# The neighbour product kept as a high and a low part from the projection loop on

**Profiler page.** One profiled execution on the slowest core, in us unless ns is written; L12 is line 12 of the kernel. 1 busy time (PEld: TensorE's weight loads), 2 busy tenths in 40 slices (PEclk: granted clock), 3 DMA queues, 4 the chain that ended last, 5 costly groups with the idle time before them and its releaser, 6 DMA issues.

```text
span 1405.2 us, 34540 instructions
## 1 busy us (share of the span) xinstructions
PE 1304.9 (93%) x9990; PEld 1176.2 (84%) x9990; DVE 1140.2 (81%) x4228; ACT 688.8 (49%) x1533; POOL 476.6 (34%) x687
## 2 busy tenths in 40 slices
PE   1999999998987999999999999999999999985995
PEld 0888888887766999999999999999999999974773
DVE  5999999998999778777888888888877778863773
ACT  1566666664343444444444444444444444432773
POOL 4233333333786022222222222222222222222775
PEclk9999999999897999999999999999999999985997
DMA  9300000000328200000000000000000000043651
GB/s 221 59 22 22 20 20 22 22 22 23 102 90 232 73 9 8 7 7 7 7 7 8 7 7 7 7 7 13 10 7 7 7 7 7 8 128 100 192 174 39
DMA packets 61982, 61.46 MB, mean 44 GB/s; under 512 B 22626, under 2 KB 56378, under 8 KB 61749
## 3 DMA queue, kind: packets, MB, share of 16 engines
q1 hardware_dynamic: 41702, 39.47, 11.2%
q0 software_dynamic: 12736, 19.80, 4.7%
q10 hardware_dynamic: 7504, 1.74, 0.6%
HBM read 30.97 MB, written 34.04 MB: 46 GB/s over the span
## 4 chain that ended last, share of the span: by engine, by line
PE 85%; DVE 9%; issue 3%; DMA 1%; POOL 1%; DVEq 0%; ACT 0%; POOLq 0%; ACTq 0%
PE ps L910 22%; PE ps L911 22%; PE ps L823 12%; PE ps L900 10%; PE ps L806 6%; PE ps L1037 3%; PE ps L1046 3%; PE ps L1027 2%; PE ps L846 2%; DVE x_sb L1287 1%; DVE den L1215 1%; DVE oht L1257 1%; DMA dst_i<-in_dst 1%; DVE ohs L1258 1%; PE ps L816 1%
## 5 line engine op out<-in xcount | busy, mean ns | idle before, releaser
L910 PE MATMUL ps<-y_hi,cnt_T 128*126 128x258 f32 x2600 | 702.8, 303 | 16.3 <-DVE y_lo L1244 9.5
L911 PE MATMUL ps<-y_lo,cnt_T 128*126 128x256 f32 x2600 | 648.9, 282 | 0.0
L730 ACT CAST cnt_T<-ps 128x512 fp32r<-128x512 f32 x650 | 379.5, 588 | 442.4 <-PE ps L900 439.5
L910 PEld LDWEIGHTS ps<-y_hi,cnt_T 128*126 128x126 f32 x2600 | 489.9, 188 | 26.2 <-DVE y_lo L1244 9.8
L911 PEld LDWEIGHTS ps<-y_lo,cnt_T 128*126 128x126 f32 x2600 | 489.5, 188 | 0.0
L1258 DVE TENSOR_SCALAR ohs<-iota_b,cols 128x256 bf16<-128x256 bf16 x1300 | 386.5, 298 | 0.0
L1257 DVE TENSOR_SCALAR oht<-iota_b,cols 128x128 bf16<-128x128 bf16 x1300 | 340.3, 262 | 7.5 <-PE ps L900 1.7
L900 PE MATMUL ps<-ohs,oht 128*128 128x256 bf16 x1300 | 251.2, 278 | 4.2 <-DVE ohs L1258 4.2
L568 POOL TENSOR_SCALAR fve<-x_sb 125x1 f32<-125x1 f32 x50 | 13.9, 277 | 343.2 <-DVE x_sb L1302 343.2
L900 PEld LDWEIGHTS ps<-ohs,oht 128*128 128x128 bf16 x1300 | 79.8, 98 | 33.7 <-DVE ohs L1258 5.0
L1282 DVE TENSOR_SCALAR cm<-ps 125x2 f32<-125x2 f32 x25 | 4.0, 159 | 125.2 <-PE ps L911 125.2
(11 more groups left out here) (195 smaller groups left out, 2102.6 us busy)
## 6 DMA issues: line engine op xcount, KB each, us to landing
tokens_in<-nobody SPq DMA_DIRECT2D x2, 5200.0 KB, 31.3
xs<-tokens_in SPq DMA_DIRECT2D x40, 260.0 KB, 2.9
y_table<-yz SPq DMA_DIRECT2D x50, 125.0 KB
x_sb<-in_x SPq DMA_DIRECT2D x1, 4928.0 KB
y_raw<-in_w SPq DMA_DIRECT2D x1, 2088.1 KB
y_raw<-in_w SPq DMA_DIRECT2D x1, 2048.0 KB
out<-ys,xs POOLq DMA_INDIRECT x80, 2.5
y_raw<-y_table,window_ix POOLq DMA_INDIRECT x52, 2.7
```

Source lines behind the costliest of these rows:

```text
L730: act.copy(cnt_T[par][:].rearrange("p t h n -> p (t h n)"), ps[:, par, :]).then_inc(a_cn, 1)
L910: pe.matmul(ps[0:NB + 1, 2 + h, 0:D + 2], w, y_hi[:, g, :], start=(first and t == 0), stop=False)
L911: mm = pe.matmul(ps[0:NB + 1, 2 + h, 0:D], w, y_lo[:, g, :], start=False, stop=(last and t == 1))
```

**Starting point.**

| what | before |
|---|---|
| median of 3 runs | 1404.48 us (1401.56 to 1410.31) |
| the profiled execution | 1407.03 us, span 1405.2 us |
| TensorE busy | 1304.9 us (93%) |
| VectorE busy | 1140.2 us (81%) |
| ScalarE busy | 688.8 us (49%) |
| GpSimd busy | 476.6 us (34%) |
| chain that ended last, share of TensorE | 85% |

**Computes.**

```python
xn = _layernorm(x)
agg  = segment_sum(xn[nbr], dst)            # dst and nbr are the edges' two ends
mean = agg / max(cnt, 1)
gnn  = xn @ W1.T + b1 + mean @ W2.T + b2
x = x + gnn + mix(xn)                       # mix: linear attention, 8 heads
x = x + experts(_layernorm(x))              # argmax router, relu(relu(x W1 + b1) W2 + b2)
```

**Patch.** In the projection loop ScalarE, besides copying the product out of PSUM, copies its neighbour half once more, rounded to the matmul format, as the high part; GpSimd subtracts that from the copy to get the low part. The table in DRAM holds both (2 KB a row, low first), and a gather brings both. TensorE reads the two parts from the gathered window. Nothing is split in block 0, and the copies and subtracts there are gone. The gathered windows now overlap buffers of the attention, so the gathers from window 25 on wait for the attention's groups. The weights of the experts come to lie in the windows' memory, and the second load of them starts earlier in the last block. The second path is changed likewise.

```diff
-    y_table = nc.dram_tensor("y_table", [N, D], F32).ap()
+    y_table = nc.dram_tensor("y_table", [N, 2 * D], F32).ap()
...
-        y_raw = routing.enter_context(nc.sbuf_tensor("y_raw", [128, NG, D], F32))[:]
+        yy = rt("yy", [128, NG, YW], F32R)
...
             def store_y(s, par):
-                sp.wait_ge(a_y, s + 1)
-                sp.dma_start(y_v[:, bass.ds(s, 1), :], yz[:, par:par + 1, 0:D]).then_inc(y_out[par], 16)
+                sp.wait_ge(a_hi, s + 1)
+                sp.wait_ge(p_lo, s + 1)
+                sp.dma_start(y_v[:, bass.ds(s, 1), :], yt[:, par:par + 1, :].bitcast(F32)).then_inc(y_out[par], 16)
...
-                sp.wait_ge(pe_d, NI * QP)
+                sp.wait_ge(pe_d, (NI - 1) * QP + (W1_AT * YW + 2 * NE * H) // (2 * YW) + 1)
             sp.dma_start(w1_sb, w1).then_inc(s_ew, 16)
...
+            def low(s, par):
+                gp.wait_ge(a_y, s + 1)
+                gp.wait_ge(a_hi, s + 1)
+                gp.tensor_tensor(yt[:, par, 0:D], yz[:, par, 0:D], yt[:, par, D:2 * D].bitcast(F32), ALU.subtract).then_inc(p_lo, 1)
...
-            run_mixed(gp, [(AHEAD, NS, of_pair(root1)), (AHEAD + 4, NS, add_root), (AHEAD + 4, NS, add_exponents)], AHEAD + 7,
+            run_mixed(gp, [(AHEAD, NS, of_pair(root1)), (AHEAD + 4, NS, add_root), (AHEAD + 4, NS, low), (AHEAD + 4, NS, add_exponents)], AHEAD + 7,
...
-                gp.indirect_dma_start(y_raw[:, g, :], None, y_table,
+                gp.indirect_dma_start(yy[:, g, 0:2 * D], None, y_table,
...
+                gp.memset(yy[:, 0:FREE, 2 * D:YW].bitcast(F32), 1.0).then_inc(p_one, 1)
                 for g in range(NG):
+                    if g >= FREE:
+                        gp.wait_ge(v_qs, min(-(-((g + 1) * YW - NG * D) // (2 * D)), G))
                     window(g)
+                gp.memset(yy[:, FREE:NG, 2 * D:YW].bitcast(F32), 1.0).then_inc(p_one, 1)
...
-            with gp.If(fast == 1):
-                gp.wait_ge(v_qs, G)
-                gp.memset(y_hi[:, :, D:D + 2].bitcast(F32), 1.0).then_inc(p_one, 1)
-                for w in range(NG):
-                    if w % SHARE:
-                        gp.wait_ge(a_hi, w + 1)
-                        gp.tensor_tensor(y_lo[:, w, :], y_raw[:, w, :], y_hi[:, w, 0:D].bitcast(F32), ALU.subtract).then_inc(p_lo, 1)
...
                 wait(act, v_base, s - 1)
+                wait(act, p_lo, s - 1)
+                act.copy(yz[:, par], ps[0:NB, 4 + par, :]).then_inc(a_y, 1)
                 if isinstance(s, int):
                     wait(act, y_out[par], s // 2 * 16)
                 else:
                     act.wait_ge(y_out[par], (s - par) * 8)
-                act.copy(yz[:, par], ps[0:NB, 4 + par, :]).then_inc(a_y, 1)
+                act.copy(yt[:, par, D:2 * D], ps[0:NB, 4 + par, 0:D]).then_inc(a_hi, 1)
...
-            def high(w):
-
-                if w % WL == 0:
-                    act.wait_ge(w_in[w // WL], 16 * min(WL, NG - w))
-                act.copy(y_hi[:, w, 0:D], y_raw[:, w, :]).then_inc(a_hi, 1)
...
+                wait(pe, a_hi, s - 1)
                 wait(pe, a_y, s - 1)
                 project(ps[0:NB, 4 + par, :], par, wyz_h, wyz_l).then_inc(pe_yz, 1)
...
-                        pe.matmul(ps[0:NB + 1, 2 + h, 0:D + 2], w, y_hi[:, g, :], start=(first and t == 0), stop=False)
-                        mm = pe.matmul(ps[0:NB + 1, 2 + h, 0:D], w, y_lo[:, g, :], start=False, stop=(last and t == 1))
+                        pe.matmul(ps[0:NB + 1, 2 + h, 0:D + 2], w, yy[:, g, D:YW], start=(first and t == 0), stop=False)
+                        mm = pe.matmul(ps[0:NB + 1, 2 + h, 0:D], w, yy[:, g, 0:D], start=False, stop=(last and t == 1))
...
-                        mine = (2 * q + 1) // SHARE + 1
-                        pe.wait_ge(v_lo, mine)
-                        pe.wait_ge(p_lo, 2 * q + 2 - mine)
+                        for k in range(2 * q // WL, (2 * q + 1) // WL + 1):
+                            pe.wait_ge(w_in[k], 16 * min(WL, NG - k * WL))
                         if q == 0:
                             pe.wait_ge(p_one, 1)
+                        if q == FREE // 2:
+                            pe.wait_ge(p_one, 2)
...
-            def low(w):
-
-                v.wait_ge(a_hi, w + 1)
-                v.tensor_tensor(y_lo[:, w, :], y_raw[:, w, :], y_hi[:, w, 0:D].bitcast(F32), ALU.subtract).then_inc(v_lo, 1)
...
-                    for w in (2 * q, 2 * q + 1):
-                        if w % SHARE == 0:
-                            low(w)
```

More of the change, by code:

```diff
@@ L27 @@
 TWICE = NG * GE - E
-W1_AT = -(-NE * (D + 1) // D)
+YW = 2 * D + 2
+W1_AT = -(-NE * (D + 1) // YW)
+FREE = 25
 PG = 80
@@ L36 @@
 WL = 5
-LEAD = 5
-SHARE = 4
 BEHIND = 2736
@@ L186, in gps_layer @@
         hm0 = rt("hm0", [128, 128])
+        yt = rt("yt", [NB, 2, 2 * D], F32R)
         routing.close()
-        y_raw = routing.enter_context(nc.sbuf_tensor("y_raw", [128, NG, D], F32))[:]
+        yy = rt("yy", [128, NG, YW], F32R)
         routing.close()
-        y_lo = sb("y_lo", [128, NG, D], F32R)[:]
+        w2_sb = rt("w2_sb", [128, NE, D + 1])[0:H + 1]
+        w1_sb = rt("w1_sb", [128, 2, NE, H])
+        routing.close()
+        grow = rt("grow", [128, UN, YW])
+        routing.close()
+        sb("first_windows", [128, NG * D])
         phase = ExitStack()
@@ L227, in gps_layer @@
         phase.close()
-        y_hi = pb("y_hi", [128, NG, D + 2], F32R)
+        pb("last_windows", [128, NG * (D + 2)])
         cnt_T = [pb(f"cnt_T{k}", [128, 2, 2, 128], F32R) for k in range(2)]
@@ L236, in gps_layer @@
         phase.close()
-        flat = y_raw.rearrange("p g d -> p (g d)")
-        w2_sb = flat[0:H + 1, 0:NE * (D + 1)].rearrange("p (e d) -> p e d", d=D + 1)
-        w1_sb = flat[:, W1_AT * D:W1_AT * D + 2 * NE * H].rearrange("p (c e h) -> p c e h", c=2, h=H)
         xs = pb("xs", [128, XB, 2, XR])
@@ L288, in gps_layer @@
         ixb = pb("ixb", [128, 2, UN // 2], U32)
-        grow = pb("grow", [128, UN, D + 1])
         oneh = pb("oneh", [128, 2, PASS * NB])
@@ L331, in gps_layer @@
             "r_oh", "r_pre", "pe_rk", "r_prod", "r_r", "r_ohr", "v_val", "pe_rt", "a_rv", "r_ready"))
-        p_lo, a_hi, v_lo, v_o, pe_a, a_cn, pe_d, v_cm, v_cr, v_ev, x1_ready = (sem(n) for n in (
-            "p_lo", "a_hi", "v_lo", "v_o", "pe_a", "a_cn", "pe_d", "v_cm", "v_cr", "v_ev", "x1_ready"))
+        p_lo, a_hi, v_o, pe_a, a_cn, pe_d, v_cm, v_cr, v_ev, x1_ready = (sem(n) for n in (
+            "p_lo", "a_hi", "v_o", "pe_a", "a_cn", "pe_d", "v_cm", "v_cr", "v_ev", "x1_ready"))
         v_cols = sem("v_cols")
@@ L530, in _ @@
                 gp.memset(dst2[:], 0).then_inc(s_c, 1)
-                gp.memset(grow[:], 1.0).then_inc(s_c, 1)
+                gp.memset(grow[:, :, 2 * D:YW], 1.0).then_inc(s_c, 1)
                 gp.iota(nodes[:], [[1, PASS], [NS, NB]], base=0, channel_multiplier=0,
@@ L550, in gather @@
                             gp.sem_inc(alone_gp, 1)
-                            gp.indirect_dma_start(grow[:, kk, 0:D], None, y_table,
+                            gp.indirect_dma_start(grow[:, kk, 0:2 * D], None, y_table,
                                                   bass.IndirectOffsetOnAxis(ap=ixb[:, hf, k:k + 1], axis=0)
@@ L707, in keep_turned @@
                 act.copy(qsT[:, par].rearrange("p c n -> p (c n)"), ps[:, 2 + par, 0:500]).then_inc(a_qt, 1)
-            def high(w):
-                if w % WL == 0:
-                    act.wait_ge(w_in[w // WL], 16 * min(WL, NG - w))
-                act.copy(y_hi[:, w, 0:D], y_raw[:, w, :]).then_inc(a_hi, 1)
             act.wait_ge(r_fit, 1)
             fast = act.value_load(fits[0:1, 0:1], min_val=0, max_val=1)
[L717 to L724, removed]
+            run(act, G, [(0, keep_turned)], peel=8)
             def counts(n, par):
@@ L739, in _ @@
                 for q in range(QP):
-                    for w in range(2 * (G - LEAD + q), min(2 * (G - LEAD + q) + 2, NG)):
-                        high(w)
                     counts(q, q % 2)
@@ L993, in edges @@
                     for c in range(PASS):
-                        mm = pe.matmul(ps[0:NB, c, 0:D + 1], oneh[:, k % 2, c * NB:(c + 1) * NB], grow[:, k, :],
-                                       start=(first and k == 0), stop=(last and k == UN - 1), skip_group_check=True)
+                        pe.matmul(ps[0:NB, c, 0:D + 1], oneh[:, k % 2, c * NB:(c + 1) * NB], grow[:, k, D:2 * D + 1],
+                                  start=(first and k == 0), stop=False, skip_group_check=True)
+                        mm = pe.matmul(ps[0:NB, c, 0:D], oneh[:, k % 2, c * NB:(c + 1) * NB], grow[:, k, 0:D],
+                                       start=False, stop=(last and k == UN - 1), skip_group_check=True)
                     mm.then_inc(pe_e, 1)
```

**Outcome.** Change in run time: +0.45%.

The changed kernel takes 1409.36 us (median of 6 runs, 1407.04 to 1410.64) against 1402.5 us (median of 6, 1400.73 to 1410.31) for the kernel before, timed beside it. The ratio is 1.0045, with a 95% interval of 1.0028 to 1.0062: slower, by 6.9 us between the medians.

The account below looks back on a forecast made before the run. It took TensorE's waits for late low halves and one-hots to bound block 0, and nearly full TensorE and VectorE the projection loop. Sum: 1404.5 - 16 + 6, so 1394 us, range 1384 to 1405.

Parts of the forecast that it names:

- a way to a slower kernel: Projection loop: each of 50 steps pays the whole 0.5 us stretch of contended VectorE operations, losing 25 us, giving 1414 us.
- Block 0: First neighbour-sum block: without subtracts and high copies TensorE starts about 418 us, ends at 449 to 453, gaining 16 us.
- Settled blocks stay: Neighbour-sum blocks after block 0: claimed unchanged, with no gain or loss counted.
- The loop: Projection loop: GpSimd's added work slows VectorE's 16-bit operations by 0.1 to 0.15 us over 50 steps, costing 6 us.
- The gathers and the expert stage: Gathers move twice the bytes at one per 1.3 us, counted 0; expert stage stays, its earlier weight load off the chain.

**Why the prediction was wrong: the blocks that were not edited.**

The forecast was 1394 us (1384 to 1405), from 16 us gained in block 0 and 6 us lost in the projection loop; the change made the kernel slower, from 1402.5 to 1409.4 us. The main cause is the 24 settled blocks (blocks 1 to 24 of the neighbour sums), which took 13.2 us more in the profiled executions, 11 of them by a collision of GpSimd and VectorE that the change brought into them; beside it the loop lost 11.5 us and not 6. Against them stand 18.5 us gained in attention and block 0. The prediction also named a way to a slower kernel, 0.5 us lost in each of 50 steps of the loop, 25 us in all; that is not what happened.

**Block 0: right.** The prediction said that without the subtracts there, TensorE would not wait for late low halves and late one-hots. Its waits fell from 14.6 us to 1.5, the comparisons from 722 and 765 to 309 and 280 ns, and the granted clock from 430 to 450 us rose from 0.76 to 1.00. In the kernel before, TensorE was busy for 4.3 of the 10 us from 414 us on, and in the next 10 the granted clock was 0.51, about the lower of its two levels (1.2 GHz of 2.4); in the changed kernel TensorE was busy for 9.5 of the same 10 us, and the clock stayed at the upper one. From the loop's last keys to the end of block 0 it took 107.3 us, not 125.8; the forecast, block 0 done at 449 to 453 us with the loop's end at 342.6, had been 106 to 110. In three profiled executions of kernels in which attention and block 0 are as before, this stretch took 121.3, 125.8 and 130.8 us, at mean granted clocks of 0.91, 0.76 and 0.61 between 430 and 450 us, so the gain is 14 to 23.5 us, from execution to execution.

**"Settled blocks stay": the step that failed.** The prediction put the settled blocks at no change, with a reason for the expert stage (a weight load that is not on the chain) and none for them. They went from 32.73 to 33.28 us each. GpSimd adds a bias to a later block's tile in each of them, in 1.3 us, and a one-hot (the comparison by which VectorE marks edges for TensorE's counts) that begins just after it takes 1.40 us and not 0.30. Before, the addition began 0.19 us after the start of the last one-hot that TensorE would need soon, and that one-hot kept its 0.30 us; in the changed kernel it began 0.03 us before it, in 22 of the 24 blocks, and TensorE waited for one-hots, 4.1 us in the 12 blocks of 700 to 1100 us, where it had waited 0. With GpSimd's addition moved behind the sending of the tokens, and nothing else, the changed kernel took 1400.5 us for 1409.4 and a block 32.81 us; the same move in the kernel before left it at 1402.3 us, as it was. With the addition 0.9 us earlier the kernel before took 1414.4 us and a block 33.10 us, with the same 1.40 us in 22 of its blocks. So the collision, and not the wider windows that TensorE now reads, is the cause of 11 of the 13 us. A collision alone is not yet a cost: in the kernels with the moved addition a one-hot is held for 2.2 us in 22 of the blocks, at a place where TensorE does not wait for it. The rest, about 0.08 us a block, lies in the products that read the windows; a small cost of the wider windows is not ruled out.

What brought the two together goes back to 13 of VectorE's instructions. The change takes them, the low subtracts, out of block 0, ahead of the settled blocks, and in these the first one-hot after a copy of the block's statistics then starts 0.12 us later and GpSimd's addition 0.13 us earlier, against that copy. With 13 memsets of an unused element in their place, the changed kernel took 1400.1 us and both distances were again what they had been. That run also adds a small tile. Whether it is the place of the later instructions that counts, and why, no run here shows.

**The loop: the mechanism right, the term too small.** The prediction said that GpSimd's longer work would slow VectorE's 16-bit operations, put that at 0.1 to 0.15 us in each of 50 steps, and got 6 us. With GpSimd's subtract cut to one column of 256 the loop ended at 343.1 us and not 354.1, so the subtract is the cost; the ScalarE copy, the doubled rows and the new waits together cost 0.5 us. The size was an estimate from no row of the loop, and half of what the loop lost, 0.23 us a step. The cost is not spread evenly either. GpSimd's roots come in every second step and push its tensor operations onto VectorE's scan, values and rank one-hots, the three by which it ranks and routes the edges. In VectorE's timeline, the step of the changed kernel without a root, then the one with a root, and last a step with a root in the kernel before:

```profile
150.27 0.97 DVE L1107 TENSOR_TENSOR_SCAN pre<-restart,ohI 128x400 bf16<-128x400 bf16 x1
151.17 0.54 DVE L1116 TENSOR_TENSOR vals<-ohI,vds 128x800 bf16<-128x800 bf16 x1
151.64 1.21 DVE L1138 TENSOR_TENSOR ohr<-rank,iota_r 128x2048 bf16<-128x2048 bf16 x1
...
154.04 0.57 DVE L1122 SCALAR_TENSOR_TENSOR prod<-ps,ohI 128x400 f32<-128x400 f32 x1 [0.86 <-PE ps L791]
...
156.35 1.28 DVE L1107 TENSOR_TENSOR_SCAN pre<-restart,ohI 128x400 bf16<-128x400 bf16 x1
157.54 1.05 DVE L1116 TENSOR_TENSOR vals<-ohI,vds 128x800 bf16<-128x800 bf16 x1
158.52 1.76 DVE L1138 TENSOR_TENSOR ohr<-rank,iota_r 128x2048 bf16<-128x2048 bf16 x1
```

```profile
151.89 0.98 DVE L1110 TENSOR_TENSOR_SCAN pre<-restart,ohI 128x400 bf16<-128x400 bf16 x1
152.78 1.05 DVE L1119 TENSOR_TENSOR vals<-ohI,vds 128x800 bf16<-128x800 bf16 x1
153.76 1.76 DVE L1141 TENSOR_TENSOR ohr<-rank,iota_r 128x2048 bf16<-128x2048 bf16 x1
```

In the changed kernel all three are slow in the step with a root (4.09 us together) and none in the other (2.72). In the kernel before, two of the three were slow there already: the last two, as shown (3.79 us), and in every other such step the first two (1.32, 1.04 and 1.21, 3.57 us). So the subtract adds a third, some 0.4 us in every second step, 10 us in 25 of them. With the subtract of one column two were slow again, the scan and the rank one-hots (1.28, 0.54 and 1.75 us). The fast step's spare time is not kept: VectorE waits 0.86 us there for TensorE's ranks, and TensorE waits for VectorE's one-hots in the slow one. Steps take 6.02 and 6.55 us in turn, from the starts of ScalarE's product copies (103.13, 109.15, 115.70), where they took 6.05 on average before. VectorE's busy share of the loop even fell, from 162.8 to 157.7 us of 170, while it set the pace of every second step.

On the contention itself, the Trainium skill's page GPSIMD Engine Reference, under Specifications, says that GpSimd's SBUF interfaces are shared with VectorE and that they contend with VectorE's operations in a two-port mode or with two SBUF inputs. The trace agrees as far as it goes: the one-hots (0.30 to 1.40 us), the scan, the values and the rank one-hots stretch, while the rank sum, with one 32-bit input, keeps its 0.83 to 0.85 us.

**The gathers and the expert stage: right.** GpSimd issued a gather each 1.3 us with doubled rows too, at 208 GB/s for 99 in 380 to 400 us, and TensorE did not wait for the last of them. Behind the blocks the changed kernel took 147.6 us, and the kernel before 151.3, 147.2 and 145.8 in three executions (the last two with the bias addition moved), so no difference shows there. No run has both the moved addition and the short subtract, so what the change would be worth without either loss stays open.

**What to carry to other kernels.**

Where GpSimd and VectorE work side by side, an edit also moves the moments at which they meet, in stages that it does not touch: compare the period of each stage before and after, and look in one period for an operation of VectorE that takes several times its usual time, with the GpSimd operation that covers it. Such GpSimd work is best put where the engine that waits for VectorE still has work in hand; here that alone took 9 us off the changed kernel, though the operation of VectorE that GpSimd then met was held for longer. And where a cost falls on every second step, read it from a step of that kind before and after: part of the slowness seen there may have been there before.

**What the runs showed of the hardware that was not expected.**

Thirteen VectorE instructions more or fewer ahead of a loop went with a shift of 0.12 us in the start of one operation in that loop, each time round, and with it 9 us of the kernel's time. The Trainium skill's page Runtime: NRT & Kernel Launch, under Instruction fetch mechanics, says that instructions are fetched in blocks of 256 and that crossing from one to the next is mostly hidden; whether the 0.12 us are such a crossing, no run here shows.

A one-hot that begins just after GpSimd's 1.3 us addition does not run slower in proportion: it lasts until the addition is over (799.40 to 800.80 us, the addition from 799.37 to 800.72), while one that had begun 0.19 us before the addition kept its 0.30 us. The hold need not end with one operation of GpSimd: with the addition moved behind the sending of the tokens, a one-hot lasted from 811.49 to 813.66 us, through the end of GpSimd's second send (811.11 to 812.30) and the whole addition (812.32 to 813.61).
